# The decay's softplus as one Softplus activation

## The chip, the core and the metric

The kernel runs on one core of one Trainium2 chip. The core has five engines that run their own instruction streams side by side and wait for one another through semaphores: TensorE (matrix products, PE in the profile, with its weight loads as PEld), VectorE (DVE), ScalarE (ACT), GpSimd (POOL) and SyncE (SP, which here only issues DMAs). The metric is the time of one execution on the device in microseconds; the median of a few runs is compared.

## What is computed

Three residual blocks follow one another on a tensor of 2 x 512 tokens of 256 channels: half of a mixture-of-experts feed-forward block, an attention block, and the feed-forward block again, each on a layer norm of its input. The attention is a gated delta rule with 16 heads of 128 channels:

```python
q = _l2norm(einsum('bsd,de->bse', x, Wq)); k = _l2norm(... Wk); v = ... Wv
q, k, v = (_causal_dwconv_silu(t, conv_t) for t in (q, k, v))
beta = sigmoid(einsum('bsd,dh->bsh', x, Wb))
g_lin = (x @ Wfa) @ Wfb
sp = softplus(g_lin + dt_bias)
g_forget = -exp(A_log) * sp
def step(Sst, inp):                      # for each token
    qt, kt, vt, gt, bt = inp
    Sst = Sst * exp(gt)[..., :, None]
    err = vt - einsum('bhk,bhkv->bhv', kt, Sst)
    Sst = Sst + bt[..., None, None] * kt[..., :, None] * err[..., None, :]
    return Sst, einsum('bhk,bhkv->bhv', qt, Sst)
```

Then come an RMS norm of each head's output, a sigmoid gate and the output projection Wo. The change concerns the line `sp = softplus(...)` alone.

## The kernel before

The attention works in chunks of 64 tokens. Heads are taken in groups of four (G), so a tile holds 4 heads x 2 batches; 4 groups x 8 chunks make 32 items (NCK). Inside a chunk the recurrence is solved as a triangular system: products of keys with keys at six levels of block size (1 to 32 tokens, `level_products`), an inverse built up over the levels (`tmat`, its turned form `tt`, `fmat`, and the copies `copy_natural`, `copy_turned`), then a solve, the outputs and the new state.

The order is written out by hand. Each engine has a function `slot(t)`, called for t from -5 to 33, and each call does steps of several items at once: item t (`n0`) and t-1 (`n1`) in the chunk's mathematics, t-2 (`n2`) in the output, t+4 and t+5 (`im4`, `im5`) in the columns that are prepared ahead (projection, norm, convolution, decay). Slots -5 to -1 are a lead-in, slots 2 to 27 have all the parts, and from slot 28 on nothing is left to prepare. An engine runs its instructions strictly in the order of its `slot`, and `after(sem, count)` is a wait for another engine's signal. Where a wait is implied by an earlier one it is left out or written for the first slots only.

The softplus is prepared once in a slot, for item t+4, on a tile of 128 x 512. TensorE's `decay_columns` puts g_lin into a PSUM bank (`F_BANK`) and signals `f_done`. The kernel uses softplus(z) = max(z, ln(1 + exp(min(z, 40)))): ScalarE computes `zc` = relu(40 - z) from the bank (L688, with a bias `clip` = 40 - dt_bias), then exp(40 - zc) (L691), then, behind the copy `tmat` (L697), ln(1 + .) into `sp` (L701). VectorE adds the bias to the bank once more and takes the maximum (L1381), and signals `sp_ready`. ScalarE then computes the decay `dec` = exp(-exp(A_log) * sp) (L718).

Behind `dec` stand, on ScalarE, the copies `rs` (L721) and `tmat` of level 1 (L614, for which TensorE's products of level 3 wait), and on GpSimd the products of neighbouring tokens' decays (L462, which waits for `dec_ready`) and, next in GpSimd's queue, two memsets that clear a quarter of the block `tt` (L466, `clear_turned`). TensorE's solve (L990) waits for `turned_cleared`, the signal of that memset.

ScalarE evaluates its functions from tables that are loaded in sets. `table(name)` issues a load (an ACT_TABLE_LOAD, L609) when the set named isn't the one loaded. Copy, Square and Relu are in the sets used here. Exp and Ln are in one set, Silu and Tanh (used at the end of a slot) in another, so a full slot has two loads: one ahead of the softplus's Exp, one ahead of the first Silu.

Of the kernel before, what the change touches and what calls it, by code (L numbers as in the profile page):

```python
# [21 lines left out]
ALU = mybir.AluOpType  # L22
# [6 lines left out]
P = 128  # L29
B, S, HID = 2, 512, 256  # L30
H, D = 16, 128
# [12 lines left out]
NL = len(LEVELS)  # L44
LN_EXP = "natural_log_exp_and_others"
SILU_TANH = "silu_and_others"
EPS_L2, EPS_RMS, EPS_LN = 1e-6, 1e-5, 1e-5
SCALE = float(D) ** -0.5
SOFT_MAX = 40.0
RW = (1 + E) * R  # L50
NROW = RW + 1
DT = 3 * TAPS
# [20 lines left out]
def build(nc, a, out):  # L73
    ctx = ExitStack()
    with ctx:
        def sb(name, shape):
            return ctx.enter_context(nc.sbuf_tensor(name, shape, F32))

        def sems(names):
            return [ctx.enter_context(nc.semaphore(x)) for x in names.split()]  # L80
# [10 lines left out]
        eps_ln = sb("eps_ln", [P, HALF])  # L91


        rs, us, osq, og, oT, kst, vs, zc, sp = (sb(x, [P, UN])[:, :] for x in "rs us osq og oT kst vs zc sp".split())
        sdec = sb("sdec", [P, B, UN])
        tmat = sb("tmat", [P, UC])[:, :]
        rows1, rows2 = rs[:, 0:P], rs[:, P:2 * P]
# [2 lines left out]
        rl = sb("rl", [P, UN])[:, :]  # L100
        pad = sb("pad", [P, 3, B, TAPS - 1 + PW])
        hist = sb("hist", [P, G, 3, B, TAPS - 1])
        clip = sb("clip", [P, H])
        soft_max = sb("soft_max", [P, 1])
        chan = sb("chan", [P, DT + 1, H])
        rmsc = sb("rmsc", [P, 1])
        negA = sb("negA", [P, H])
# [72 lines left out]
        in_gate = sems("in_gate_even in_gate_odd")  # L180
        in_wo = sems("in_wo_even in_wo_odd")
        in_w = sems("in_w0 in_w1 in_w2 in_w3")
        beta_stored, clip_ready = sems("beta_stored clip_ready")
        conv0_done, conv1_done, conv2_done, conv3_done, dec_ready, decayed1 = sems(
            "conv0_done conv1_done conv2_done conv3_done dec_ready decayed1")
        decayed2, decayed3, decayed5, diag_done, diag_ready, f_done = sems(
# [26 lines left out]
            "v_conv3_done v_copied v_done v_tapped vs_ready wo_done")  # L213
        x_added, y1_done, y2_done, y3_done, y4_done, y5_done = sems(
            "x_added y1_done y2_done y3_done y4_done y5_done")
        z_clipped, z_exp, z_ln = sems(
            "z_clipped z_exp z_ln")

        block = ctx.enter_context(nc.Block())

# [179 lines left out]
        def _(eng):  # L400
# [1 line left out]
            for i, v in enumerate((EPS_L2, EPS_LN)):  # L402
                eng.memset(eps[:, i:i + 1], v)
            eng.memset(mhalf[:, :], -0.5)
            eng.memset(soft_max[:, :], SOFT_MAX)
            eng.memset(eps_ln[:, :], EPS_LN)
            eng.memset(eps_sum[:, :], EPS_RMS * D / (SCALE * SCALE))
            eng.memset(ident[:, :], 0.0).then_inc(pool_chain, 1)
# [65 lines left out]
            def slot(t):  # L474
                p, q = t % 2, 1 - t % 2
                im4 = t + 4
                nm1 = t + 1
                n0 = t
                n2 = t - 2
                if 0 <= n2 < NCK:  # L480
                    after(totals2_ready, n2 + 2)
                    after(rms_ready, n2 + 0)
                    after(history_in, n2 + 6)
                    after(history_out, n2 + 6)
                    after(totals1_ready, n2 + 3)
                    after(turned4_ready, n2 + 1)
                    clear_turned(p).then_inc(turned_cleared, 1)
                if 0 <= n0 < NCK:
                    after(turned_cleared, n0 - 1)
                    after(decayed2, n0)  # L490
                    after(totals1_ready, n0 + 1)
                    block_totals(p, 1).then_inc(totals2_ready, 1)
                if 0 <= n2 < NCK:
                    after(turned_cleared, n2 + 1)
                    after(osq_ready, n2 + 1)
                    eng.tensor_tensor(ssq[:, 1], ssq[:, 0], eps_sum[:, :], ALU.add).then_inc(rms_chain, 1)  # L496
                    eng.wait_ge(rms_chain, n2 + 1)
                    eng.tensor_tensor(ssq[:, 2], ssq[:, 1], mhalf[:, :], ALU.pow).then_inc(rms_ready, 1)
                if 0 <= im4 < NCK:
                    after(turned_cleared, im4 - 5)  # L500
                    if im4 <= 5:
                        after(v_conv3_done, im4)
                    history_in_of(im4).then_inc(history_in, 1)
                    after(turned_cleared, im4 - 5)
                    after(history_in, im4 + 1)
                    if im4 <= 5:
                        after(k_normed, im4 + 1)
                    if im4 <= 5:
                        after(v_copied, im4 + 1)
                    eng.tensor_copy(hist[:, im4 % G], pad[:, :, :, PW:]).then_inc(history_out, 1)  # L510
                if 0 <= nm1 < NCK:
                    after(turned_cleared, nm1 - 2)
                    if nm1 >= 29:
                        after(decayed1, nm1)
                    after(dec_ready, nm1 + 4)
                    block_totals(q, 0, chunk(dec, nm1 % NCH)).then_inc(totals1_ready, 1)

# [16 lines left out]
        def _(eng):  # L534
# [107 lines left out]
            def slot(t):  # L642
# [29 lines left out]
                if 0 <= im4 < NCK:  # L672
                    if im4 == 0:
                        ln_move(1, 1)
                        decay_low(0)
                    if im4 == 1:
                        gate_low(0)
                        decay_low(1)
                    if im4 == 2:
                        gate_low(1)  # L680
                        beta_exponent()
                    if im4 == 3:
                        beta_copies()
                    if im4 == 0:
                        eng.wait_ge(clip_ready, 1)
                    if im4 <= 4:
                        after(f_done, im4 + 1)
                    eng.activation(zc, bank[F_BANK][:, :], ACT.Relu, bias=clip[:, head_of(im4):head_of(im4) + 1], scale=-1.0).then_inc(z_clipped, 1)  # L688
                    table(LN_EXP)
                    after(z_clipped, im4 + 1)  # L690
                    eng.activation(zc, zc, ACT.Exp, bias=soft_max[:, :], scale=-1.0).then_inc(z_exp, 1)  # L691
                if 0 <= n0 < NCK:
                    if n0 <= 0:
                        after(t0_done, n0 + 1)
                    after(y5_done, n0)
                    after(turned4_ready, n0)
                    eng.activation(tmat, bank[T0_BANK][:, 0:UC], ACT.Copy).then_inc(t0_ready, 1)  # L697
                if 0 <= im4 < NCK:
                    table(LN_EXP)
                    after(z_exp, im4 + 1)  # L700
                    eng.activation(sp, zc, ACT.Ln, bias=1.0).then_inc(z_ln, 1)  # L701
                if 0 <= n2 < NCK:
                    after(ot_done, n2 + 1)
                    eng.activation(oT, bank[OT_BANK][:, :], ACT.Copy).then_inc(ot_ready, 1)  # L704
# [82 lines left out]
        def _(eng):  # L787
# [241 lines left out]
            def slot(t):  # L1029
# [47 lines left out]
                if 0 <= im4 < NCK:  # L1077
# [16 lines left out]
                    if im4 == 4:  # L1094
                        eng.wait_ge(low_copied, 3)
                    after(diag_ready, im4 - 3)
                    if im4 <= 3:
                        after(sp_ready, im4)
                    decay_columns(im4).then_inc(f_done, 1)
                if 0 <= im5 < NCK:  # L1100
                    eng.wait_ge(in_w[im5 % G], 64 * (im5 // (2 * G)) + 64)
# [99 lines left out]
        def _(eng):  # L1201
# [81 lines left out]
            eng.tensor_copy(flat[:, P:P + nrow2], bank[7][:, 0:nrow2])  # L1283
            eng.tensor_copy(rmsc[:, :], bank[7][:, nrow2:nrow2 + 1]).then_inc(chan_ready, 1)
            eng.wait_ge(chan_ready, 1)
            eng.tensor_scalar(clip[:, :], chan[:, DT, :], -1.0, SOFT_MAX, ALU.mult, ALU.add).then_inc(clip_ready, 1)
            eng.wait_ge(in_ffn, 16 * N_FFN)
            eng.wait_ge(pool_free, 1)
            ffn_logits(0, 0)
# [75 lines left out]
            def slot(t):  # L1365
# [7 lines left out]
                if 0 <= im4 < NCK:  # L1373
                    after(conv0_done, im4 + 1)
                    conv(1, im4).then_inc(conv1_done, 1)
                    if im4 == 0:
                        ln_move(1, 1)
                    if im4 == 2:
                        beta_inverse()
                    after(z_ln, im4 + 1)  # L1380
                    eng.scalar_tensor_tensor(out=sp, in0=bank[F_BANK][:, :], scalar=chan[:, DT, head_of(im4):head_of(im4) + 1], in1=sp, op0=ALU.add, op1=ALU.max).then_inc(sp_ready, 1)  # L1381
                if 0 <= n0 < NCK:
                    after(y1_done, n0 + 1)
                    inverse_sum(1)
# [148 lines left out]
```

## Time and profile before

| | us |
|---|---|
| timed runs, median of 3 (lowest, highest) | 942.79 (942.67, 944.27) |
| the profiled execution | 945.35 |
| its span in the trace | 943.3 |
| TensorE busy in the span | 859.7 (91%) |
| VectorE busy | 827.8 (88%) |
| ScalarE busy | 677.0 (72%) |
| GpSimd busy | 142.4 (15%) |
| table loads on ScalarE in the slots | 58, 74.4 in all |

The span is what lies between the first and the last instruction in the trace; the profiled execution's own time is some 2 us more. Busy time is an average over the lead-in, the middle part and the end; the middle part, some 165 to 790 us, is where the three large engines are nearly full. The chain of waits is followed back from the end of the program: each piece was released by the piece before it.

### The profile page before, as it was taken

What the parts mean: (1) busy time and instruction counts of PE and PEld (TensorE: products, weight loads), DVE (VectorE), ACT (ScalarE), POOL (GpSimd) and SP (SyncE); (2) the same over time, 40 slices, a digit from 0 to 9 for tenths busy, and PEclk for the clock granted to TensorE, in tenths of its full rate; (3) what the DMA queues carried; (4) which work ended last, traced back from release to release, by engine and by line L of the source; (5) the groups of instructions that cost most, each with busy time, mean ns of one, the idle gap of its engine ahead of it and who ended that gap; (6) DMA issues with size and microseconds to landing.
All of it is one profiled execution on the core that took longest, in us unless ns stands there. A gap on an engine that the chain in (4) does not pass through costs nothing.

```text
span 943.3 us, 45531 instructions
## 1 busy us (share of the span) xinstructions
PE 859.7 (91%) x20394; PEld 607.8 (64%) x20394; DVE 827.8 (88%) x1740; ACT 677.0 (72%) x1652; POOL 142.4 (15%) x307
## 2 busy tenths in 40 slices
PE   4889689999999999999999999999999997888876
PEld 3634356766766667666667666666666666777765
DVE  6677899999999999999999999999999899768634
ACT  3377758888888788888888788878887786545431
POOL 8000111111111111111111111011111011111100
PEclk9999889999999999999999999999999899988888
DMA  6200111100000011300001112000000000000001
GB/s 160 68 0 4 43 34 34 46 14 15 15 4 18 21 33 34 90 14 4 14 3 34 35 34 79 15 15 15 15 15 15 14 15 13 16 5 3 4 1 44
DMA packets 29079, 24.84 MB, mean 26 GB/s; under 512 B 4627, under 2 KB 24277, under 8 KB 28885
## 3 DMA queue, kind: packets, MB, share of 16 engines
q1 hardware_dynamic: 28884, 21.94, 8.5%
q8 instruction: 160, 2.62, 1.2%
q14 instruction: 35, 0.28, 0.1%
HBM read 20.82 MB, written 1.11 MB: 23 GB/s over the span
## 4 chain that ended last, share of the span: by engine, by line
PE 53%; DVE 33%; ACT 8%; issue 5%; DMA 0%; SPq 0%; DVEq 0%; ACTq 0%
PE psum L883 7%; PE psum L941 6%; PE psum L1025 6%; DVE pairs L1362 5%; PE psum L916 4%; DVE kq L1344 4%; PE psum L898 3%; PE psum L990 3%; PE psum L997 3%; DVE state L1334 3%; PE psum L983 3%; PE psum L976 3%; PE psum L893 3%; DVE ks L1346 2%; DVE qkv L1320 2%
## 5 line engine op out<-in xcount | busy, mean ns | idle before, releaser
L883 PE MATMUL psum<-hT,gw 128*128 128x512 f32 x384 | 185.8, 609 | 0.8 <-ACT hT L553 0.8
L1315 DVE SCALAR_TENSOR_TENSOR qkv<-pad,chan,qkv 128x512 f32<-128x512 f32 x192 | 144.1, 792 | 0.1
L883 PEld LDWEIGHTS psum<-hT,gw 128*128 128x128 f32 x384 | 71.7, 193 | 85.3 <-issue 83.1
L1344 DVE TENSOR_TENSOR kq<-kq,tot 128x512 f32<-128x512 f32 x160 | 109.3, 683 | 8.7 <-PE psum L916 8.7
L1362 DVE COPY_PREDICATED pairs<-masks,psum 128x256 f32<-128x256 uint8 x192 | 101.3, 527 | 15.1 <-PE psum L916 9.1
L916 PE MATMUL psum<-kq,ks 128*32 128x32 f32 x5120 | 77.7, 201 | 18.0 <-ACT oT L704 11.8
L614 ACT ACTIVATE tmat<-psum 128x128 f32<-128x128 f32 x128 | 35.9, 280 | 74.9 <-PE psum L941 74.7
L941 PEld LDWEIGHTS psum<-fmat,pairs 32*32 32x32 f32 x4096 | 46.0, 107 | 58.3 <-issue 48.7
L622 ACT ACTIVATE rr<-rl 64x512 f32<-64x512 f32 x128 | 80.3, 627 | 1.7
L462 POOL TENSOR_TENSOR tot<-dec 128x256 f32<-128x256 f32 x32 | 30.4, 951 | 317.9 <-ACT dec L718 298.8
L916 PEld LDWEIGHTS psum<-kq,ks 128*32 128x32 f32 x5120 | 58.6, 114 | 27.8 <-ACT oT L704 14.3
L609 ACT ACT_TABLE_LOAD x58 | 74.4, 1283 | 1.0
L1320 DVE SCALAR_TENSOR_TENSOR qkv<-pad,chan,qkv 128x512 f32<-128x512 f32 x96 | 72.2, 752 | 3.3 <-ACT qkv L654 3.3
L628 ACT ACTIVATE sdec<-state,gamma 128x128 f32<-128x128 f32 x232 | 71.4, 415 | 0.0
L1346 DVE TENSOR_TENSOR ks<-ks,tot 128x256 f32<-128x256 f32 x160 | 66.6, 416 | 0.0
L1025 PE MATMUL psum<-gwo,oT 128*128 128x256 f32 x256 | 64.5, 395 | 0.8 <-ACT oT L704 0.8
L941 PE MATMUL psum<-fmat,pairs 32*32 32x16 f32 x4096 | 58.0, 181 | 4.5 <-DVE fmat L1326 3.7
L941 PE MATMUL psum<-tmat,pairs 32*32 32x16 f32 x4096 | 57.3, 181 | 4.4 <-ACT tmat L697 2.3
L697 ACT ACTIVATE tmat<-psum 128x256 f32<-128x256 f32 x32 | 12.3, 385 | 65.2 <-DVE pairs L1329 64.6
L496 POOL TENSOR_TENSOR ssq<-ssq,eps_sum 128x4 f32<-128x4 f32 x32 | 6.4, 199 | 334.8 <-ACT osq L634 334.8
L1329 DVE STREAM_TRANSPOSE pairs<-tmat 128x256 f32<-128x256 f32 x128 | 56.7, 443 | 0.0
L941 PEld LDWEIGHTS psum<-tmat,pairs 32*32 32x32 f32 x4096 | 45.1, 108 | 17.8 <-issue 9.5
(171 smaller groups left out, 1907.8 us busy)
## 6 DMA issues: line engine op xcount, KB each, us to landing
bb<-beta_rows SPq DMA_DIRECT2D x32, 256.0 KB, 3.3
gw<-in_L_attn_Wq SPq DMA_DIRECT2D x16, 128.0 KB, 2.3
gw<-in_L_attn_Wk SPq DMA_DIRECT2D x16, 128.0 KB, 2.4
gw<-in_L_attn_Wv SPq DMA_DIRECT2D x16, 128.0 KB, 2.3
gwo<-in_L_attn_Wo SPq DMA_DIRECT2D x4, 512.0 KB, 6.6
x<-in_L_attn_hidden_states SPq DMA_DIRECT2D x4, 256.0 KB, 4.7
gfb<-in_L_attn_Wfb SPq DMA_DIRECT2D x16, 64.0 KB, 2.2
ggb<-in_L_attn_Wgb SPq DMA_DIRECT2D x4, 256.0 KB, 5.3
```

The costliest lines, as they stand in the source:

```text
L609: eng.preload_act_table_set(name)
L622: last = eng.activation(rr[rows(h), t], rl[rows(t)], ACT.Exp, scale=-0.5)
L628: last = eng.activation(unit(sdec[:, b], u), unit(state[:, b], u), ACT.Copy, scale=gamma[:, p, u * B + b:u * B + b + 1])
L883: last = eng.matmul(two(bank[to]), gw[:, t, kt, hh * D:(hh + 1) * D], two(hT[:, kt])[:, :, h * PW:(h + 1) * PW], start=(kt == 0), stop=(kt ...
L916: last = eng.matmul(o[to, :, u, j * per:(j + 1) * per], ks[:, p, at], half(kq[:, p, :, at], h, 1), start=True, stop=True)
L941: last = eng.matmul(o[quarter(b, j), u, j * per:(j + 1) * per], block_of(left, b, u, j), half(block_of(right, b, u, j), h, upper), start=T ...
L1025: last = eng.matmul(bank[WO_BANK][:, 0:HID], unit(oT, u), gwo[:, n // NCH % 2, u, :], start=(u == 0), stop=(u == G - 1))
L1315: last = eng.scalar_tensor_tensor(out=piece(t, i), in0=src, scalar=tap_weight(t, tap, i), in1=piece(t, i), op0=ALU.mult, op1=ALU.add)
L1320: return eng.scalar_tensor_tensor(out=piece(2, i), in0=pad[:, 2, :, tap:tap + PW], scalar=tap_weight(2, tap, i), in1=piece(2, i), op0=ALU. ...
L1344: eng.tensor_tensor(half(kq[:, p], h, 1), half(kq[:, p], h, 1), lower.rearrange("p (a n o) -> p a n o", a=1, o=1).broadcast_to((P, 2, nb, ...
L1346: last = eng.tensor_tensor(half(ks[:, p], h, 0), half(ks[:, p], h, 0), spread(upper, h), ALU.mult)
L1362: return eng.copy_predicated(half(o, h, 1), mask, bank[L_BANK[l]][:, 0:UC].rearrange("p (a n t) -> p a n t", a=2, t=h))
```

## The change

The three passes on ScalarE and the one on VectorE are replaced by one activation, `Softplus`, with dt_bias as its bias, straight from the PSUM bank into `sp`. Softplus lies in a table set of its own, so a full slot names three sets in turn: softplus, Exp with Ln, Silu with Tanh. The load for `dec` is asked for where it always was, but is now really issued there. ScalarE signals `sp_ready` itself. Since VectorE's step has gone, three waits that it implied are written out: GpSimd's L462 on `decayed1` in every slot, TensorE's `decay_columns` on `sp_ready` in every slot, ScalarE's Softplus on `f_done` in every slot.

```diff
+SOFTPLUS = "softplus"
-SOFT_MAX = 40.0
...
-            eng.memset(soft_max[:, :], SOFT_MAX)
...
                 if 0 <= nm1 < NCK:
                     after(turned_cleared, nm1 - 2)
-                    if nm1 >= 29:
-                        after(decayed1, nm1)
+                    after(decayed1, nm1)
                     after(dec_ready, nm1 + 4)
                     block_totals(q, 0, chunk(dec, nm1 % NCH)).then_inc(totals1_ready, 1)
...
                     if im4 == 0:
-                        eng.wait_ge(clip_ready, 1)
-                    if im4 <= 4:
-                        after(f_done, im4 + 1)
-                    eng.activation(zc, bank[F_BANK][:, :], ACT.Relu, bias=clip[:, head_of(im4):head_of(im4) + 1], scale=-1.0).then_inc(z_clipped, 1)
-                    table(LN_EXP)
-                    after(z_clipped, im4 + 1)
-                    eng.activation(zc, zc, ACT.Exp, bias=soft_max[:, :], scale=-1.0).then_inc(z_exp, 1)
+                        eng.wait_ge(chan_ready, 1)
+                    table(SOFTPLUS)
+                    after(f_done, im4 + 1)
+                    eng.activation(sp, bank[F_BANK][:, :], ACT.Softplus,
+                                   bias=chan[:, DT, head_of(im4):head_of(im4) + 1]).then_inc(sp_ready, 1)
...
-                if 0 <= im4 < NCK:
-                    table(LN_EXP)
-                    after(z_exp, im4 + 1)
-                    eng.activation(sp, zc, ACT.Ln, bias=1.0).then_inc(z_ln, 1)
...
                     after(diag_ready, im4 - 3)
-                    if im4 <= 3:
-                        after(sp_ready, im4)
+                    after(sp_ready, im4)
                     decay_columns(im4).then_inc(f_done, 1)
...
-            eng.tensor_scalar(clip[:, :], chan[:, DT, :], -1.0, SOFT_MAX, ALU.mult, ALU.add).then_inc(clip_ready, 1)
...
-                    after(z_ln, im4 + 1)
-                    eng.scalar_tensor_tensor(out=sp, in0=bank[F_BANK][:, :], scalar=chan[:, DT, head_of(im4):head_of(im4) + 1], in1=sp, op0=ALU.add, op1=ALU.max).then_inc(sp_ready, 1)
```

On ScalarE, from the first pass of the softplus to the copy of level 1 (`tmat`, 128x64x2), a full slot reads before:

```order
L688 ACTIVATE zc<-psum,clip 128x512
L609 ACT_TABLE_LOAD
L691 ACTIVATE zc<-zc,soft_max 128x512
L697 ACTIVATE tmat<-psum 128x256
L701 ACTIVATE sp<-zc 128x512
L704 ACTIVATE oT<-psum 128x512
L708 ACTIVATE sq<-psum 128x512
L711 ACTIVATE sq<-psum 128x512
L714 ACTIVATE kst<-psum 128x512
L718 ACTIVATE dec<-sp,negA 128x2x256
L721 ACTIVATE rs<-psum 128x512
L614 ACTIVATE tmat<-psum 128x64x2
```

The same place on ScalarE in the changed kernel, where line numbers are 5 to 12 lower:

```order
L603 ACT_TABLE_LOAD
L682 ACTIVATE sp<-psum,chan 128x512
L689 ACTIVATE tmat<-psum 128x256
L692 ACTIVATE oT<-psum 128x512
L696 ACTIVATE sq<-psum 128x512
L699 ACTIVATE sq<-psum 128x512
L702 ACTIVATE kst<-psum 128x512
L603 ACT_TABLE_LOAD
L706 ACTIVATE dec<-sp,negA 128x2x256
L709 ACTIVATE rs<-psum 128x512
L608 ACTIVATE tmat<-psum 128x64x2
```

The load has moved to the front of the three passes' place, the Ln behind `tmat` is gone, and a second load stands between `kst` and `dec`.

On GpSimd, from the product that waits for `dec` to the clearing of the next slot's `tt` (the tile is named `pairs`), with the waits, a slot reads before:

```order
L462 TENSOR_TENSOR tot<-dec 128x256 [waits dec_ready,turned_cleared]
L466 MEMSET pairs 32x4x32 [waits history_out,totals1_ready,history_in,turned4_ready,rms_ready,totals2_ready]
L466 MEMSET pairs 32x4x32
L460 TENSOR_TENSOR tot<-tot 128x128 [waits totals1_ready,decayed2,turned_cleared]
L496 TENSOR_TENSOR ssq<-ssq,eps_sum 128x4 [waits osq_ready,turned_cleared]
```

And the same place on GpSimd in the changed kernel:

```order
L457 TENSOR_TENSOR tot<-dec 128x256 [waits dec_ready,decayed1,turned_cleared]
L461 MEMSET pairs 32x4x32 [waits history_out,totals1_ready,history_in,turned4_ready,rms_ready,totals2_ready]
L461 MEMSET pairs 32x4x32
L455 TENSOR_TENSOR tot<-tot 128x128 [waits totals1_ready,decayed2,turned_cleared]
L491 TENSOR_TENSOR ssq<-ssq,eps_sum 128x4 [waits osq_ready,turned_cleared]
```

Nothing moves there but the new wait on `decayed1`; the memsets stand behind the product that waits for `dec`, before and now.

## Rows read from the trace of the kernel before

**Rows 1.** Busy time by stretch: stretch, length, busy (instructions) per engine, TensorE's clock, DMA

```profile
711.47:736.48 25.01, 24.45 (x624) 16.94 (x622) 23.96 (x52) 19.07 (x45) 3.68 (x8) 1.00 0.06 14
736.48:763.59 27.11, 25.56 (x603) 17.48 (x602) 24.24 (x52) 20.73 (x50) 4.00 (x8) 0.87 0.04 13
```

**Rows 2.** Chain of work that ended last, slot 12: start, length, engine and line

```profile
409.74 0.39 ACT tmat L697
410.13 0.52 ACT sp L701
410.64 0.50 ACT oT L704
...
425.21 0.49 PE psum L907 x16
...
425.79 0.39 DVE pairs L1362
```

**Rows 3.** ScalarE in order of time, slot 12: start, length, instruction, idle before and releaser

```profile
405.29 0.68 ACT L688 ACTIVATE zc<-psum,clip 128x512 f32<-128x512 f32 x1
405.99 1.28 ACT L609 ACT_TABLE_LOAD   x1
407.28 0.72 ACT L691 ACTIVATE zc<-zc,soft_max 128x512 f32<-128x512 f32 x1
409.74 0.39 ACT L697 ACTIVATE tmat<-psum 128x256 f32<-128x256 f32 x1 [1.74 <-DVE pairs L1329]
410.02 0.62 ACT L701 ACTIVATE sp<-zc 128x512 f32<-128x512 f32 x1
410.54 0.59 ACT L704 ACTIVATE oT<-psum 128x512 f32<-128x512 f32 x1
...
411.97 0.62 ACT L714 ACTIVATE kst<-psum 128x512 f32<-128x512 f32 x1
412.45 0.75 ACT L718 ACTIVATE dec<-sp,negA 128x512 f32<-128x512 f32 x1
413.06 0.63 ACT L721 ACTIVATE rs<-psum 128x512 f32<-128x512 f32 x1
414.17 0.29 ACT L614 ACTIVATE tmat<-psum 128x128 f32<-128x128 f32 x1 [0.48 <-PE psum L941]
```

**Rows 4.** TensorE in order of time, slot 12: levels 2 and 3 (L916), the solve (L990)

```profile
411.18 0.46 PE L916 MATMUL psum<-kq,ks 128*32 128x32 f32 x32 [0.47 <-ACT oT L704]
...
413.66 0.44 PE L941 MATMUL psum<-fmat,pairs 32*32 32x16 f32 x32
...
414.61 0.46 PE L916 MATMUL psum<-kq,ks 128*32 128x32 f32 x32
...
415.37 1.09 PE L990 MATMUL psum<-rs,pairs 64*64 64x128 f32 x16
```

**Rows 5.** GpSimd in order of time: slot 12, then L462 in slots 27 and 28

```profile
413.35 1.00 POOL L462 TENSOR_TENSOR tot<-dec 128x256 f32<-128x256 f32 x1 [10.07 <-ACT dec L718]
414.58 0.43 POOL L466 MEMSET pairs<- 32x128 f32 x2 [0.23 <-POOL tot L462]
...
791.21 0.71 POOL L462 TENSOR_TENSOR tot<-dec 128x256 f32<-128x256 f32 x1 [9.14 <-ACT dec L718]
...
810.85 0.61 POOL L462 TENSOR_TENSOR tot<-dec 128x256 f32<-128x256 f32 x1 [5.80 <-issue]
```

**Rows 6.** GpSimd and ScalarE in order of time where ScalarE waits for GpSimd

```profile
911.16 1.01 POOL L498 TENSOR_TENSOR ssq<-ssq,mhalf 128x4 f32<-128x4 f32 x1
912.26 1.28 ACT L639 ACTIVATE og<-og,ssq 128x128 f32<-128x128 f32 x4 [0.46 <-POOL ssq L498]
```

**Rows 7.** Chain of work in slot 27, the VectorE step of the softplus

```profile
789.65 0.66 DVE sp L1381
```

**Rows 8.** ScalarE in order of time in the lead-in, slots -2 and -1

```profile
86.18 0.69 ACT L729 ACTIVATE rl<-psum,eps 128x512 f32<-128x512 f32 x1 [0.57 <-PE psum L898]
...
96.04 0.69 ACT L729 ACTIVATE rl<-psum,eps 128x512 f32<-128x512 f32 x1 [0.57 <-PE psum L898]
```

More of the change, by code:

```diff
@@ L91, in build @@
         eps_ln = sb("eps_ln", [P, HALF])
-        rs, us, osq, og, oT, kst, vs, zc, sp = (sb(x, [P, UN])[:, :] for x in "rs us osq og oT kst vs zc sp".split())
+        rs, us, osq, og, oT, kst, vs, sp = (sb(x, [P, UN])[:, :] for x in "rs us osq og oT kst vs sp".split())
         sdec = sb("sdec", [P, B, UN])
@@ L102, in build @@
         hist = sb("hist", [P, G, 3, B, TAPS - 1])
-        clip = sb("clip", [P, H])
-        soft_max = sb("soft_max", [P, 1])
         chan = sb("chan", [P, DT + 1, H])
@@ L182, in build @@
         in_w = sems("in_w0 in_w1 in_w2 in_w3")
-        beta_stored, clip_ready = sems("beta_stored clip_ready")
+        beta_stored, = sems("beta_stored")
         conv0_done, conv1_done, conv2_done, conv3_done, dec_ready, decayed1 = sems(
@@ L215, in build @@
             "x_added y1_done y2_done y3_done y4_done y5_done")
-        z_clipped, z_exp, z_ln = sems(
-            "z_clipped z_exp z_ln")
         block = ctx.enter_context(nc.Block())
```

## The prediction

> **What bounds the kernel now.** The views were read in this order: busy time by stretch, the chain of work that ended last, and then ScalarE, TensorE and GpSimd in order of time through one slot of the long middle part. All times inside that slot (slot 12, 400 to 426 us) stand for the 25 slots 2 to 26, which repeat it. The table of stretches [rows 1] shows three engines that are nearly full: in a slot of 25.01 us TensorE is busy 24.45, VectorE 23.96, ScalarE 19.07. Busy shares don't say which of them sets the length, so the next view is the chain [rows 2]. It leaves TensorE after the products of level 5 (L907), runs through VectorE from L1362 on, comes to ScalarE with the copy of `tmat` (L697, start 409.74), then the Ln of the softplus (L701, 0.52), then the copy of `oT` (L704, 0.50), and goes back to TensorE, which has the rest of the slot. So one of the four instructions of the softplus lies on the path that sets a slot, the Ln. The VectorE step (L1381) is not in this piece of the chain. In TensorE's order of time [rows 4] the same is seen from the other side: TensorE idles 0.47 in a slot, before the products of level 2 (L916), and it waits there for `oT`.
>
> **The change, step by step.** I count from X, the start of the `tmat` copy on ScalarE (409.74). X itself is released by VectorE's L1329 [rows 3], at the end of a run of VectorE work that starts with TensorE's level 5, and no removed instruction lies in that run.
>
> *What goes from ScalarE.* Relu, Exp and Ln go, Softplus comes. Relu to the load is 0.70, the load 1.28, Exp follows at 407.28, and then ScalarE idles 1.74 before X [rows 3]. In the new order the load of the softplus set and Softplus stand in that place. From the Relu's start to X are 4.45 us; after a load of 1.29 there remain 3.16 for Softplus. No row shows a Softplus. Its nearest row is the Relu, which reads the same bank with the same bias: 0.68. The other end is the three passes that it replaces, some 2.0. Both fit in 3.16, so it costs nothing, and I take 0.68 for it. The Ln was between `tmat` and `oT`: `oT`, both squares and `kst` all start 0.52 earlier, at X+0.28, and `kst` at X+1.71 (411.97 less 409.74 less 0.52). TensorE's wait of 0.47 before L916 is gone: level 2 can start at X+0.92 instead of X+1.44.
>
> *What is added.* The exponential `dec` (L718) needs the other set again, so a second load now stands between `kst` and `dec`. A load waits for the instruction ahead to end: the Relu ends at 405.97, the load starts at 405.99, and Exp starts 1.29 after that [rows 3]. So here: `kst` ends at X+1.71+0.62 = X+2.33, the load starts at X+2.35, `dec` at X+3.64, where it was at X+2.71 (412.45). `dec` is 0.93 later, and all that is behind it on ScalarE is as late: `rs` 0.61 after `dec` at X+4.25, and the copy `tmat` of level 1 (L614) 0.48 after that (the step from one copy of 512 to the next) at X+4.73, where it was at X+4.43 with 0.48 of idle ahead of it. Two paths go from here to TensorE.
>
> *First path, ScalarE to level 3.* TensorE's products of level 3 wait for that copy. It ends at X+5.01, and 0.05 later (as `oT` ends 411.13, L916 starts 411.18) they start: X+5.06. Before, they started at 414.61 = X+4.87 [rows 4]. So 0.19 is lost by this path: the idle time has moved from level 2 to level 3 and is larger there.
>
> *Second path, GpSimd.* GpSimd's product of neighbours (L462) waits for `dec`, and behind it in GpSimd's queue stand the two memsets that clear a quarter of `tt` (L466); TensorE's solve (L990) waits for these. Before: `dec` ended 413.20, L462 started 413.35, took 1.00, the memsets start 0.23 after it and end at 415.01 [rows 5]. The solve started at 415.37 [rows 4]. GpSimd's signal takes 0.09 to reach another engine (L498 ends 912.17, ScalarE starts 912.26 [rows 6]), so the slack was 0.27. Now `dec` ends at X+4.39, L462 starts at X+4.54. Its length depends on what VectorE does beside it: 1.00 in the middle part, 0.71 at 791, 0.61 at 811 [rows 5]. VectorE is 0.66 earlier by then, since its own step is gone: the pair of convolutions at which L462 was 1.00 long is over, and VectorE comes to wait for level 3 while L462 runs. So I take a value near the short ones, 0.74, with 0.61 and 1.00 as ends. L462 ends at X+5.28, the memsets run from X+5.51 to X+5.94, the solve starts at X+6.03. Before it started at X+5.63. This path loses 0.40 (0.27 with 0.61, 0.66 with 1.00), and it ends last. Behind the solve TensorE, ScalarE and VectorE follow as before, so a slot grows by 0.40. The new wait of GpSimd's L462 on `decayed1` costs nothing: VectorE gives it before X, four microseconds ahead of `dec`. TensorE's new wait on `sp_ready` asks for the Softplus of the slot before, long done.
>
> *What goes from VectorE.* L1381 is 0.66 in the chain. In the middle part it gains nothing, as VectorE then waits for level 3. In slots 0 and 27 it does lie in the chain (at 112.9 and 789.6, [rows 7] has one of the two): 2 x 0.66 = 1.32 gained. In slot 1 VectorE's gain and ScalarE's delay meet; I take 0 there, between -0.66 and +0.4.
>
> *The lead-in.* In slots -4 to -1 there was no switch from Exp to Ln to Exp; now each has two loads. In slots -4 and -3 TensorE's long products, which don't wait for ScalarE there, hide the delay. In slot -2 the reload puts 1.29 + 0.14 ahead of the Ln `rl` (L729), which had 0.57 idle and 0.10 of overlap there [rows 8]: 0.76 late, and this delay runs on into slot -1. There load and Softplus (1.29 + 0.68) take the place of the three passes (some 2.0) at the same length, and the reload adds 0.72 more by the same sum (0.57 and 0.14). ScalarE is the chain from there to the first slot: 1.48 lost.
>
> *Sum.* 25 x 0.40 = 10.0, less 1.32, plus 1.48: +10.2 us. The profiled execution took 945.35 (span 943.3) and the median of the three timed runs is 942.79; the change is the same for either, so 955.5 for a profiled run and 953.0 for the median.
>
> The rows let a load cost 1.29 and the rest of the instruction ahead. The Trainium skill ("ScalarE: Activation LUTs", What ACT_TABLE_LOAD costs) says otherwise: a drain of about 1.38 us comes on top, 2.66 for every switch. By that rule each reload would cost some 1.4 more, and the estimate from that page is 990. The rows speak against it: Exp starts 1.31 after the Relu's end [rows 3].
>
> **Rivals.** *Faster: the saved Ln and VectorE step decide, and the reload is hidden.* For it: VectorE is busy 23.96 of 25.01, loses 0.66 a slot, and the Ln is in the chain. TensorE has 0.47 of idle to give: 25 x 0.47 + 1.32 - 1.48 = 11.6 less, 931. The place is the slack of the solve, the point is 0.27: it decides if `dec` comes at most 0.27 later, that is if the reload adds no more than 0.6 instead of 1.29. Against it: the load is 1.28 in every row, and nothing idles between `kst` and `dec`.
>
> *No difference.* If GpSimd's clear is not the last to arrive, because L462 is short and its signal quicker, the first path's 0.19 remains: 25 x 0.19 + 0.16 = +4.9, 947.7. That belongs to my forecast. For a time within 0.2% (some 1.9 us, about what a measurement of this kernel can tell from no change) the first path too must be 0.1 shorter than worked out.
>
> *Much slower, by the clock.* TensorE will idle in a slot before level 3 (0.7, as it is there 0.52 earlier and released 0.19 later) and before the solve (0.2): 0.87 in all, where it was 0.47. In one slot of the middle part, at the turn of a chunk where it waits most, its granted clock fell to half for a while: mean 0.87, and a slot of 27.11 beside 25.01 [rows 1]. Each such fall costs 2.1. There are three such turns and the clock fell at one; if it falls at all three, +4.2. If it fell in a third of the ordinary slots, 8 x 2.1 = 17, 970. Against it: 0.87 of some 25 us leaves TensorE 96% busy, and waits of 0.47 in every slot [rows 4] never brought the clock down.
>
> *A reload that costs double.* If the second load in a slot is not like the first and takes 1.28 more, 0.40 becomes 1.68, and the two reloads on the lead-in's path 2.6 more: 942.8 + 25 x 1.68 + 0.2 + 2.6 = 987.6. Against it: the two loads of a slot that the rows do show are equal in form, and the one at 405.99 takes 1.28. The Trainium skill's page named above comes out near this. *That the change doesn't do what it says:* a Softplus over 3.2 us would push X; a microsecond more is 25 us, 978. Both are unlikely by the rows.
>
> **How the numbers follow.** My forecast, a slot longer by the reload, has 0.73, and its own range is 947 to 960 (0.19 to 0.66 a slot). No difference has 0.08. Faster by the hidden reload has 0.12. The clock in ordinary slots has 0.04, the long load 0.02, the slow Softplus 0.01. The likeliest time is 953.0. The range goes from 946.0 (the first path alone, 947.7, less the one fall of the clock, 2.1) to 963.5 (L462 at 1.00, 959.5, and two more falls). Slower by over 0.2%: 0.73 + 0.07 = 0.80; within: 0.08; faster: 0.12.
>
> **What would show it.** Right: in ordinary slots a load between `kst` and `dec`, and `dec` starting 3.6 after X; no idle before level 2; idle before level 3 and before the solve, the latter released by GpSimd's memset; L462 at 0.6 to 0.8; slots 0.3 to 0.5 longer. Wrong: if the solve waits for ScalarE's copy of `tt` (L618) or for nothing, the second path is not the last; if a load takes more than 1.3 from the end of the instruction ahead, the reload is priced too low; if slots are shorter, something hides the reload that these rows don't show.

## The result, and the profile after

The changed kernel takes 968.87 us (median of 4 runs, 966.93 to 970.85), the kernel before 942.73 us (median of 4, 942.47 to 944.27). The ratio is 1.0272 with a 95% interval from 1.0226 to 1.0319: slower by 26.1 us, where the forecast was 10.2 and its range ended at 963.5. The profiled execution took 966.93 us with a span of 965.2, against 945.35 and 943.3 before, so the two traces differ by 21.9 us.

The first part of the page of the kernel after (busy time, share of the span, instructions), the chain by engine, and the group of the table loads:

```profile
PE 868.8 (90%) x20394; PEld 612.6 (63%) x20394; DVE 805.1 (83%) x1707; ACT 686.3 (71%) x1624; POOL 129.8 (13%) x306
...
PE 46%; DVE 28%; ACT 17%; issue 6%; POOL 3%; DMA 0%; POOLq 0%; SPq 0%; ACTq 0%; DVEq 0%
...
L603 ACT ACT_TABLE_LOAD x94 | 120.6, 1283 | 1.6
```

VectorE is busy 22.7 us less than before, ScalarE 9.3 more: 94 loads stand where 58 stood, and they take 120.6 us instead of 74.4. GpSimd and the loads are now in the chain.

Busy time by stretch, after (columns as in [rows 1]). First slots 2 to 26 together, then the profiled slot 12 and a slot in which the clock stayed up:

```profile
157.96:810.62 652.66, 618.55 (x15678) 433.87 (x15676) 588.22 (x1254) 517.24 (x1207) 85.33 (x200) 0.98 0.08 23
417.76:444.85 27.09, 26.10 (x635) 18.33 (x634) 23.46 (x51) 20.95 (x50) 3.46 (x8) 0.94 0.04 13
470.14:495.58 25.44, 24.45 (x635) 17.20 (x634) 23.45 (x51) 20.84 (x50) 3.46 (x8) 1.00 0.01 4
```

And slots 2 to 26 of the kernel before, a row that answers to the first of these:

```profile
160.99:788.45 627.46, 606.04 (x15679) 425.13 (x15677) 605.21 (x1279) 512.88 (x1233) 97.06 (x200) 0.99 0.09 24
```

These 25 slots grew by 25.2 us, which is more than the whole difference of the spans; what lies before and behind them became 3.0 and 0.3 shorter. The TensorE column divides the 25.2. Its count of instructions is the same but for one record. Its idle time went from 627.46 - 606.04 = 21.4 to 652.66 - 618.55 = 34.1, 12.7 more: waits. Its busy time went from 606.04 to 618.55, 12.5 more for the same work: for the most part a slower clock. The second and third rows show this in single slots. In the quiet slot, where the granted clock stays at 1.00, the time is 25.44; where the clock falls for a while (mean 0.94) the slot takes 27.09, 1.65 more, and TensorE's busy time is 26.10 instead of 24.45. The quiet slot has a quiet counterpart of 24.84 before (slot 12, 409.74 to the next copy `tmat`), with TensorE busy 24.35; so some 25 x 0.10 = 2.5 of the 12.5 are not the clock. (Not every slot at 1.00 is quiet: five after take 25.78 to 26.36, with other waits in them, and the kernel before has such slots too.) In the middle part the clock fell to half eight times after, seven of them away from a chunk's turn, and once before, at a turn [rows 1].

Now slot 12. ScalarE in order of time, after, to be held against [rows 3]; X is 417.76 here:

```profile
413.43 1.28 ACT L603 ACT_TABLE_LOAD   x1
414.72 0.69 ACT L682 ACTIVATE sp<-psum,chan 128x512 f32<-128x512 f32 x1
417.76 0.38 ACT L689 ACTIVATE tmat<-psum 128x256 f32<-128x256 f32 x1 [2.35 <-DVE pairs L1315]
...
419.48 0.63 ACT L702 ACTIVATE kst<-psum 128x512 f32<-128x512 f32 x1
420.12 1.28 ACT L603 ACT_TABLE_LOAD   x1
421.42 0.72 ACT L706 ACTIVATE dec<-sp,negA 128x512 f32<-128x512 f32 x1
...
422.52 0.27 ACT L608 ACTIVATE tmat<-psum 128x128 f32<-128x128 f32 x1
```

Softplus takes 0.69 and is followed by 2.35 of idle: it costs nothing. The second load has no idle time on either side. It starts as `kst` ends (420.11), and `dec` starts 1.30 behind its start, at X+3.66.

GpSimd and TensorE in the same slot, to be held against [rows 5] and [rows 4]:

```profile
422.31 0.87 POOL L457 TENSOR_TENSOR tot<-dec 128x256 f32<-128x256 f32 x1 [11.01 <-ACT dec L706]
423.41 0.43 POOL L461 MEMSET pairs<- 32x128 f32 x2 [0.23 <-POOL tot L457]
```

```profile
418.69 0.46 PE L904 MATMUL psum<-kq,ks 128*32 128x32 f32 x32
...
422.94 0.46 PE L904 MATMUL psum<-kq,ks 128*32 128x32 f32 x32 [0.75 <-ACT tmat L608]
...
423.99 1.42 PE L978 MATMUL psum<-rs,pairs 64*64 64x128 f32 x16 [0.22 <-POOL pairs L461]
425.35 3.30 PE L1013 MATMUL psum<-gwo,oT 128*128 128x256 f32 x8
```

The wait before level 2 (0.47 before) has gone. Two others are there: 0.75 before level 3, released by ScalarE's copy, and 0.22 before the solve (L978), released by GpSimd's memset. Then the solve takes 1.42 and the output projection (L1013) 3.30; in the quiet slot they take 1.09 and 1.99. The clock fell within a microsecond behind the second wait:

```profile
418.00:424.00 6.00, 5.03 (x202) 3.51 (x199) 5.18 (x12) 5.97 (x12) 1.34 (x4) 1.00 0.01 3
424.00:428.50 4.50, 4.50 (x25) 3.60 (x26) 2.83 (x7) 3.66 (x6) 0.33 (x1) 0.62 0.01 4
```

These are two stretches of slot 12: up to the solve the granted clock is 1.00 (2.4 GHz), from the solve on it averages 0.62, that is mostly 1.2 GHz.

TensorE's longest waits between 200 and 800 us, after: us in all, times, longest:

```profile
PE psum L904 <- ACT tmat L608: 16.9, 23, 0.8
PE psum L978 <- POOL pairs L461: 4.8, 20, 0.5
```

### The profile page after: what moved, and what is told of

It reads as the page before. It is cut to its first block, busy times and chain, and to the rows that moved or that the text cites. A ratio compares the mean times of both kernels' runs of the same rounds, so it can differ in the third digit from the quotient of the medians.

```text
span 965.2 us, 45498 instructions
## 1 busy us (share of the span) xinstructions
PE 868.8 (90%) x20394; PEld 612.6 (63%) x20394; DVE 805.1 (83%) x1707; ACT 686.3 (71%) x1624; POOL 129.8 (13%) x306
## 4 chain that ended last, share of the span: by engine, by line
PE 46%; DVE 28%; ACT 17%; issue 6%; POOL 3%; DMA 0%; POOLq 0%; SPq 0%; ACTq 0%; DVEq 0%
PE psum L1013 7%; PE psum L871 7%; DVE pairs L1348 5%; PE psum L929 4%; ACT L603 4%; PE psum L978 4%; DVE kq L1330 3%; PE psum L985 3%; PE psum L971 3%; DVE state L1320 3%; PE psum L881 3%; PE psum L904 3%; POOL tot L457 2%; DVE qkv L1299 2%; ACT dec L706 2%
## 5 line engine op out<-in xcount | busy, mean ns | idle before, releaser
L1301 DVE SCALAR_TENSOR_TENSOR qkv<-pad,chan,qkv 128x512 f32<-128x512 f32 x192 | 134.6, 742 | 0.2
L603 ACT ACT_TABLE_LOAD x94 | 120.6, 1283 | 1.6
L1306 DVE SCALAR_TENSOR_TENSOR qkv<-pad,chan,qkv 128x512 f32<-128x512 f32 x96 | 73.3, 764 | 3.3 <-ACT qkv L648 3.3
L1013 PE MATMUL psum<-gwo,oT 128*128 128x256 f32 x256 | 74.6, 441 | 0.8 <-ACT oT L692 0.8
L457 POOL TENSOR_TENSOR tot<-dec 128x256 f32<-128x256 f32 x32 | 27.2, 849 | 344.5 <-ACT dec L706 325.1
L1013 PEld LDWEIGHTS psum<-gwo,oT 128*128 128x128 f32 x256 | 53.8, 221 | 15.5 <-issue 7.6
```

What stands on the lines that cost most here:

```text
L603: eng.preload_act_table_set(name)
L1013: last = eng.matmul(bank[WO_BANK][:, 0:HID], unit(oT, u), gwo[:, n // NCH % 2, u, :], start=(u == 0), stop=(u == G - 1))
L1301: last = eng.scalar_tensor_tensor(out=piece(t, i), in0=src, scalar=tap_weight(t, tap, i), in1=piece(t, i), op0=ALU.mult, op1=ALU.add)
L1306: return eng.scalar_tensor_tensor(out=piece(2, i), in0=pad[:, 2, :, tap:tap + PW], scalar=tap_weight(2, tap, i), in1=piece(2, i), op0=ALU. ...
```

## Experiments

Two theories stood at the start. **A:** the reload of the table set between `kst` and `dec`, and nothing else of the change, makes the kernel slower; part of the loss are the waits that it makes directly, and the larger part comes from TensorE's clock, which falls because of them. **B (rivals):** Softplus or the third set costs by itself; or the loss is all in the waits, with the clock a by-product. The first four kernels ran on one chip beside 7 runs of the kernel before (median 941.75), the last three beside 27 (median 943.21). Ratios are to the kernel before.

### The load moved into ScalarE's idle time (hoist)

The changed kernel, with the same 94 loads, but the one for `dec` right behind Softplus:

```diff
                                    bias=chan[:, DT, head_of(im4):head_of(im4) + 1]).then_inc(sp_ready, 1)
+                    table(LN_EXP)
```

> The changed kernel with one line moved: the load of the Exp and Ln set is asked for right behind the Softplus instead of ahead of the decay's Exp. Work and number of loads (94 in the slots) stay. Theory (the place of the reload on ScalarE's path from the tmat copy X to dec is the cause): the reload lies in the 2.35 us that ScalarE idles before X, dec starts at X+2.2 instead of X+3.66, TensorE waits neither before level 2 nor level 3 nor the solve, and the clock holds in the middle part as in the kernel before. Against the kernel before a slot is 0.47 shorter: 25 x 0.47 = 11.8, and 1.3 from VectorE's step in slots 0 and 27, less 1.4 in the lead-in: 931. Rival (the third table set as such costs, wherever its loads stand, or Softplus does): 955 to 970, as in the changed kernel.

Measured: 927.46 us (925.11 to 929.15), ratio 0.9845 (0.9789 to 0.9901). ScalarE in order of time:

```profile
399.90 0.69 ACT L682 ACTIVATE sp<-psum,chan 128x512 f32<-128x512 f32 x1
400.60 1.28 ACT L603 ACT_TABLE_LOAD   x1
402.93 0.39 ACT L690 ACTIVATE tmat<-psum 128x256 f32<-128x256 f32 x1 [1.04 <-DVE pairs L1316]
...
405.12 0.75 ACT L707 ACTIVATE dec<-sp,negA 128x512 f32<-128x512 f32 x1
```

Both loads are in the idle time ahead of X, with 1.04 of it left, and `dec` is at X+2.19 instead of X+3.66. Busy time by stretch, slots 2 to 26:

```profile
158.93:771.01 612.08, 601.84 (x15678) 423.00 (x15676) 590.68 (x1254) 516.28 (x1207) 96.03 (x200) 1.00 0.09 24
```

TensorE is busy 98% at full clock, a slot takes 24.34. The time is 3.5 under the 931 that was expected: a slot gains 0.50 where 0.47 was counted, and the one fall of the clock that the kernel before has in these slots doesn't come. So all of the loss lies in where the load is issued. Softplus, its set and the 36 more loads cost nothing that shows, and with the load in its place the change gains 1.55%.

### The reload without Softplus (reload)

The kernel before, with one load more in every slot, at the place where the change has it:

```diff
-                    table(LN_EXP)
+                    eng.preload_act_table_set(LN_EXP)
                     after(sp_ready, im4 + 1)
```

> The kernel before, with one more load of the set that is already there, between kst and dec, where the changed kernel has its second load. Softplus is not used. Theory: dec comes 1.43 later than before (1.29 and the rest of kst), 0.5 more than in the changed kernel, which had given 0.52 back by dropping the Ln; the solve waits for GpSimd's memset at X+6.7, a slot is some 1.1 longer: 25 x 1.1 = 27, and 1.5 in the lead-in, and the clock falls in at least as many slots as in the changed kernel (8 x 1.6 = 13): 980 to 992. Rival (Softplus or the change of sets is the cause, not one more load): under 950.

Measured: 990.15 us (986.38 to 994.2), ratio 1.0517 (1.046 to 1.0574). ScalarE and TensorE in order of time, slot 12, X at 424.51:

```profile
427.38 1.28 ACT L716 ACT_TABLE_LOAD   x1
428.68 0.72 ACT L718 ACTIVATE dec<-sp,negA 128x512 f32<-128x512 f32 x1
```

```profile
425.96 0.46 PE L916 MATMUL psum<-kq,ks 128*32 128x32 f32 x32 [0.47 <-ACT oT L704]
...
430.20 0.46 PE L916 MATMUL psum<-kq,ks 128*32 128x32 f32 x32 [0.75 <-ACT tmat L614]
...
431.26 1.78 PE L990 MATMUL psum<-rs,pairs 64*64 64x128 f32 x16 [0.23 <-POOL pairs L466]
```

The Ln is still there, so `dec` is at X+4.17 and all three waits occur. A quiet slot is 25.96, slots 2 to 26 take 675.66 at a mean clock of 0.96, and the clock falls in 14 of the 25. The reload alone reproduces the loss, and exceeds it.

### The Ln moved ahead, without Softplus (ln_early)

The kernel before; only the Ln moves out of the path, from behind `tmat` to behind the Exp:

```diff
                     eng.activation(zc, zc, ACT.Exp, ...).then_inc(z_exp, 1)
+                    after(z_exp, im4 + 1)
+                    eng.activation(sp, zc, ACT.Ln, bias=1.0).then_inc(z_ln, 1)
...
-                    table(LN_EXP)
-                    after(z_exp, im4 + 1)
-                    eng.activation(sp, zc, ACT.Ln, bias=1.0).then_inc(z_ln, 1)
```

> The kernel before, with the Ln put right behind the Exp, ahead of the tmat copy; all else as before, VectorE's step too. Theory (the Ln on the path from X to oT is worth TensorE's wait before level 2): 25 x 0.47 = 11.8 less: 931. Rival (VectorE, busy 96% of a slot, is the bound, and only its step would give time): 942 to 943. If a part of the 0.47 is taken by the next limit, between.

Measured: 927.34 us (921.43 to 927.69), ratio 0.9835 (0.9782 to 0.9887). Busy time by stretch, slots 2 to 26:

```profile
161.49:771.41 609.92, 601.87 (x15675) 423.25 (x15674) 605.62 (x1279) 515.37 (x1233) 96.55 (x200) 1.00 0.09 24
```

This is the time of hoist, with the old softplus and VectorE's step still in it. What there was to gain is the Ln's 0.52 between `tmat` and `oT`, and moving the Ln gives it.

### The late copy kept, TensorE kept at work while it waits for it (fill)

The changed kernel with two products that nothing uses, issued where TensorE would wait for the copy ahead of level 3:

```diff
                 if 0 <= n0 < NCK:
+                    if 2 <= t <= 26:
+                        keep_busy(2, 3)
                     after(decayed2, n0 + 1)
```

> The changed kernel, with two products of 128 x 256 (0.38 each) on TensorE into a bank that is overwritten next, ahead of its wait for the level 1 copy, in slots 2 to 26. They compute nothing that is used. Theory (the idle 0.75 before level 3 brings TensorE's clock down in a third of the slots, and each fall costs 1.6 us): TensorE does not idle there, no fall or one in the middle part instead of 8, and the time comes to 953 to 957, what the reload alone costs. Rival (the falls come from something else than TensorE's waiting): 6 to 10 falls again, 966 to 972.

Measured: 953.36 us (952.02 to 954.89), ratio 1.0126 (1.008 to 1.0173). TensorE in order of time in slot 12, X at 418.04, busy time by stretch, slots 2 to 26, and TensorE's waits for GpSimd's memset between 200 and 800 us (us in all, times, longest):

```profile
422.40 1.13 PE L778 MATMUL psum<-id,ones 128*128 128x256 f32 x4
423.46 0.46 PE L904 MATMUL psum<-kq,ks 128*32 128x32 f32 x32
...
424.44 1.09 PE L978 MATMUL psum<-rs,pairs 64*64 64x128 f32 x16 [0.15 <-POOL pairs L461]
```

```profile
162.36:799.86 637.50, 628.30 (x15778) 440.58 (x15776) 587.75 (x1254) 516.09 (x1207) 87.54 (x200) 1.00 0.08 23
```

```profile
PE psum L978 <- POOL pairs L461: 0.4, 2, 0.3
```

A quiet slot takes 25.44, as after. The two products fill the first wait and end just where the memset lets the solve start (X+6.22 in the slot at 469.12, X+6.23 after), so the second wait is gone as well: TensorE is busy 25.42 of 25.44 in the slot at 494.55, and slot 12, shown above, is one of only two with a wait for the memset. The length of a quiet slot is the same without the waits, but the clock never falls, and slots 2 to 26 take 637.50. So of the 25.2 that these slots lost, 652.66 - 637.50 = 15.2 belong to the falling clock (13.5 of them lie in the eight slots in which it fell) and 637.50 - 627.46 = 10.0 to the later solve (the kernel before has one fall in its 627.46; without it this part comes nearer to the 25 x 0.60 = 15 of the quiet slots). That is near the division by TensorE's busy time above, 12.5 and 12.7; the clock's part is about half of the loss, not clearly the larger one. The rival "all in the waits" falls.

### VectorE's step alone (dve_only)

The kernel before without the maximum on VectorE; ScalarE's Ln signals `sp_ready`, and the three waits are written out as in the change:

```diff
-                    eng.activation(sp, zc, ACT.Ln, bias=1.0).then_inc(z_ln, 1)
+                    eng.activation(sp, zc, ACT.Ln, bias=1.0).then_inc(sp_ready, 1)
...
-                    after(z_ln, im4 + 1)
-                    eng.scalar_tensor_tensor(out=sp, in0=bank[F_BANK][:, :], ...).then_inc(sp_ready, 1)
```

> The kernel before without VectorE's step: the Ln on ScalarE writes sp and gives its signal. Left out is the maximum with z, which counts for z over 40 only; three waits that the step implied are written out as in the changed kernel. Theory (VectorE's 0.66 is not on the path that sets a slot of the middle part): slots of 24.84 as before, 0.66 gained in slots 0 and 27 and perhaps 1: 940.5 to 942.5. Rival (VectorE, busy 96% of a slot, bounds it): 25 x 0.47 to 0.66 less, 925 to 931.

Measured: 942.81 us (936.7 to 947.27, 12 runs), ratio 1.0005 (0.9976 to 1.0033); a quiet slot takes 24.85, as before. Busy time by stretch, slots 2 to 26:

```profile
159.09:787.21 628.12, 607.14 (x15678) 425.72 (x15676) 590.64 (x1254) 512.87 (x1232) 98.05 (x200) 0.99 0.08 23
```

VectorE is busy 14.6 us less in these slots than before, and it is worth nothing there.

### GpSimd's clear ahead of the product that waits for `dec` (clear_first)

The changed kernel, to take the second path away. On GpSimd `clear_turned` moves from the start of slot t+1 to ahead of the product in slot t; VectorE waits for the product, since GpSimd's later signal no longer implies it:

```diff
+                if 0 <= n1 < NCK:
...
+                    clear_turned(q).then_inc(turned_cleared, 1)
                 if 0 <= nm1 < NCK:
...
                     block_totals(q, 0, chunk(dec, nm1 % NCH)).then_inc(totals1_ready, 1)
...
                 if 0 <= nm1 < NCK:
+                    after(totals1_ready, nm1 + 1)
                     after(level1_done, nm1 + 1)
                     keep_pairs(q, 1).then_inc(kept1, 1)
```

> The changed kernel, with GpSimd's memsets of the next slot put ahead of the product that waits for dec, and a wait on VectorE for that product written out. Theory (the solve waits 0.2 to 0.3 for the memsets that stand behind dec in GpSimd's queue): the solve starts right behind level 3's second product, at X+5.94 instead of X+6.23, a quiet slot is 25.15 instead of 25.44, 25 x 0.29 = 7 less, and with less idle the clock falls in 8 slots or fewer: 952 to 962. Rival (GpSimd's queue is not the last to arrive): 25.44 as in the changed kernel, 966 to 970.

Measured: 947.5 us (945.06 to 954.1, 10 runs), ratio 1.0058 (1.0029 to 1.0087). GpSimd and TensorE in order of time, X at 411.63, and busy time by stretch, slots 2 to 26:

```profile
411.69 0.44 POOL L461 MEMSET pairs<- 32x128 f32 x2 [6.50 <-DVE pairs L1316]
416.18 0.87 POOL L457 TENSOR_TENSOR tot<-dec 128x256 f32<-128x256 f32 x1 [4.06 <-ACT dec L707]
```

```profile
416.82 0.46 PE L905 MATMUL psum<-kq,ks 128*32 128x32 f32 x32 [0.76 <-ACT tmat L609]
417.57 1.09 PE L979 MATMUL psum<-rs,pairs 64*64 64x128 f32 x16
```

```profile
158.50:791.49 632.99, 604.59 (x15678) 424.81 (x15676) 586.27 (x1254) 516.53 (x1207) 88.12 (x200) 1.00 0.08 23
```

The solve now starts at X+5.94 with no wait, where it was at X+6.23, and a quiet slot takes 25.15 instead of 25.44. So the first path, ScalarE to level 3, costs 0.31 of the 0.60, and the second, through GpSimd's queue, the other 0.29. The wait of 0.76 is in every slot still, but the clock now falls once, at a chunk's turn, as in the kernel before. That fits the time, which lies below the 952 to 962 expected: those left room for up to eight falls.

### Both edits (fill_clear)

> Both edits on the changed kernel: the two filling products ahead of level 3, and GpSimd's memsets ahead of its product. Theory: the two paths add up without the clock: a quiet slot of 25.15, no fall in the middle part, 953.4 less 25 x 0.29 = 946. What remains above the kernel before is the first path, ScalarE's copy of level 1 behind the reload. Rival (with the memsets early something else comes last at the same time): 952 to 954.

Measured: 949.88 us (948.72 to 954.6, 8 runs), ratio 1.007 (1.0043 to 1.0097); no fall of the clock in the middle part. TensorE in order of time, X at 416.82:

```profile
422.24 0.46 PE L905 MATMUL psum<-kq,ks 128*32 128x32 f32 x32
423.00 1.09 PE L979 MATMUL psum<-rs,pairs 64*64 64x128 f32 x16
```

Here an expectation missed: a quiet slot takes 25.39, not 25.15, and the time is 949.88, not 946. The two products, put at 0.38 each, take 1.13 in fill's rows, longer than the wait that they fill, so level 3 starts at X+5.42, bound by them, instead of X+5.19. In fill this cost next to nothing, since there the memset lets the solve start no earlier anyway (25.44 in fill, 25.39 here); so fill's split of the 25.2 stands.

## Why the prediction went wrong, point by point

**Held: the mechanism.** What bounds the kernel, the free Softplus (0.68 taken, 0.69 measured), the reload on the path between `kst` and `dec`, the vanished wait before level 2 and the two new waits are all there. `dec` was put at X+3.64 and is at X+3.66, the copy of level 1 at X+4.73 and is at X+4.76. The chain after goes through the second path, as it was worked out to do:

```profile
420.12 1.28 ACT L603
...
421.42 0.73 ACT dec L706
...
422.31 0.88 POOL tot L457
...
423.65 0.21 POOL pairs L461
...
423.99 1.42 PE psum L978 x16
```

These are pieces of the chain that ended last, slot 12. The load's price was right too: `dec` starts 1.30 after the load does. The Trainium skill ("ScalarE: Activation LUTs", What ACT_TABLE_LOAD costs) puts a switch at about 2.66; no run here shows that, neither the reloads after nor those of the kernel reload, where `dec` is also 1.30 behind the load's start.

**Failed: falls of the clock in ordinary slots were put at nothing in the sum and at a chance of 0.04 as a rival, and they are what happened.** The sum has no term for them, and the range's upper end has room for two at chunk turns; fill shows 15.2 us. The rival's working gave 8 falls in ordinary slots and 970; the trace shows 8 falls in the middle part, seven in ordinary slots, and 968.87 was measured. That the two times lie so near is partly luck: a fall costs less and a slot more than was worked out, and the trace's lead-in came out shorter. The argument against it was that waits of 0.47 in every slot had never brought the clock down [rows 4]. That row doesn't bear on the case: it shows one wait of a slot, and what came was a wait of 0.75 and, 0.83 behind its end, a second of 0.22. The other half of the argument, TensorE 96% busy, came true as a number (24.45 of 25.44 in the quiet slot), and the clock fell in slots with the same waits. The runs show that little separates the two sides: 0.75 (once 0.40) with 0.22 behind it brings falls in seven ordinary slots, 0.76 alone (clear_first) in none. The price of 2.1 for a fall was read from two unlike slots: the one of 27.11 has some 604 records, and the two others of its kind take 24.19 and 24.56 (from 335.86 and 534.45), so that fall cost 2.6 to 2.9, with the clock down for longer (mean 0.87). In an ordinary slot it is 1.65, and 15.2 for eight by fill.

**Mis-sized: the slot's 0.40.** It measured 0.60. The first path was put at 0.19 and is 0.31: level 3 starts at X+5.18, not X+5.06, because ScalarE's signal takes 0.15 here, from 422.79 to 422.94, and not the 0.05 read at `oT`. In the second path the product on GpSimd took 0.87 where 0.74 was taken (between ends of 0.61 and 1.00), and the memset's signal 0.15 instead of 0.09. This makes X+6.23 instead of X+6.03. The range of 0.19 to 0.66 for a slot held. (The ends of the range in time are some tenths off their own sums, 947.7 - 2.1 = 945.6 and 959.5 + 4.2 = 963.7; nothing hangs on it.)

**Right: VectorE gains nothing in the middle part** (dve_only). Of its 1.32 in slots 0 and 27 the half in slot 0 shows: 25.78 after and in dve_only, against 26.37 before and 26.38 and 26.39 in reload and ln_early, which keep the step, all at a mean clock of 0.87. In slot 27 the clock differs between the traces (0.94 before, 0.84 after), so its half can't be read, and in the times of dve_only, with an interval some 2.7 us wide on either side, neither can be seen.

**The lead-in's +1.48: it came, and this trace hides it.** TensorE and ScalarE in slot -2, before:

```profile
78.50 2.08 PE L889 MATMUL psum<-faT,gfb 128*128 128x512 f32 x2
...
84.41 0.60 ACT L711 ACTIVATE sq<-psum 128x512 f32<-128x512 f32 x1 [1.12 <-PE psum L883]
```

And after, with `rl` of slots -2 and -1:

```profile
77.69 1.12 PE L877 MATMUL psum<-faT,gfb 128*128 128x512 f32 x2
...
82.28 0.60 ACT L699 ACTIVATE sq<-psum 128x512 f32<-128x512 f32 x1 [1.12 <-PE psum L871]
82.90 1.28 ACT L603 ACT_TABLE_LOAD   x1
...
84.82 0.67 ACT L717 ACTIVATE rl<-psum,eps 128x512 f32<-128x512 f32 x1
...
95.56 0.69 ACT L717 ACTIVATE rl<-psum,eps 128x512 f32<-128x512 f32 x1
```

From the second square (`sq`) of slot -2 to its `rl` are 1.77 before [rows 8] and 2.54 after: 0.77 lost, where 0.76 was worked out. From one `rl` to the next are 10.74, where [rows 8] have 9.86: +0.88, where 0.72 was worked out. But the second square, which waits 1.12 for TensorE in both traces, comes 2.13 earlier after. In the trace before, TensorE's granted clock was 0.50 from 78 to 81 us, in the trace after 1.00: L889 takes 2.08, its counterpart L877 1.12. The rest of the 3.0 by which slot 2 starts earlier is 0.4 between the second `rl` and slot 0, the 0.6 of slot 0, and 1.5 in slot 1, where the clock is 1.00 instead of 0.93 (reload and ln_early, at 1.00, take 23.93 and 23.86 there, the kernel before 25.03: so some 1.1 of the 1.5 is the clock). No run shows that the change brought these clocks about; the two traces are one execution each.

**The other rivals.** "Faster: the reload is hidden" was priced at 931 and is the kernel hoist, 927.46: the mechanism was sound, and the change lacked one line for it. The doubled reload (987.6) and the slow Softplus (978) are excluded by the rows above.

**Open.** Which property of the two waits brings the clock down isn't settled. Without the second one there was no fall in an ordinary slot: not in clear_first, and not in the three slots of the changed kernel where the solve doesn't wait (from 236.67, 444.85 and 654.20); of its 22 slots with both waits eight fell. No kernel has the second wait alone, since fill leaves neither. Their sum (0.97) is a poor candidate: in slot 11 the first wait is only 0.40 in the trace (before 395.86), 0.62 with the second, and the clock falls, where 0.76 alone brought no fall. Why it falls in eight slots and not in the other 14 with both waits isn't shown. Nor is the number of falls known in the runs without a profile. They tell only their mean granted clock: 0.952 to 0.960 in the four of the changed kernel, of which the profiled one is the fastest, 0.965 to 0.974 in the ten of clear_first, and 0.961 to 0.977 in the 34 of the kernel before that stand beside the experiments.

## What to carry to other kernels

An activation that lies in another table set costs what its load displaces: issue the load where the engine idles anyway, right behind the last user of the old set, and not on demand ahead of the next consumer. When a step on one engine becomes later, follow every queue that waits for it to its last instruction; here a memset that had nothing to do with `dec` stood behind a product that waits for it, and made half of a slot's loss. And on a nearly full TensorE, price a new wait twice, once at its length and once with a fall of the clock.

## What was not expected of the hardware

In a slot of some 25 us a second wait of 0.22 made the difference for TensorE's clock in these traces: in seven ordinary slots the granted clock went to half behind two waits, 0.75 and 0.22 in six of them (0.62 in the mean of 4.5 us in slot 12), and in the ordinary slots of clear_first it stayed at 1.00 with a wait of 0.76 alone. A fall cost 1.65 us in slot 12. And two products whose results nothing uses make the kernel faster here, 953.36 instead of 968.87, since they keep the clock up.
